# Vision attention: the products that subtract the maxima read 64 rows, mostly zeros, instead of 2

## What was changed

The ones products take all 64 rows of their side, of `ones2` (which is 1.0 in every row) and of `mt`. So that the sum stays the same, `mt` is set to zero once at the start of VectorE's program; later only rows 0, 1, 64 and 65 are written.

```diff
                     for r in sides:
-                        nc.tensor.matmul(S[n % 2][0:k, r, :], ones2[64 * r:64 * r + 2, 0:k], mt[64 * r:64 * r + 2, :], start=True, stop=False)
+                        nc.tensor.matmul(S[n % 2][0:k, r, :], ones2[64 * r:64 * r + 64, 0:k], mt[64 * r:64 * r + 64, :], start=True, stop=False)
                     for r in sides:
                         ins = nc.tensor.matmul(S[n % 2][0:k, r, :], keys[layer][64 * r:64 * r + 64, j * P:j * P + k],
                                                g[64 * r:64 * r + 64, hf, :], start=False, stop=True)
...
                     m.dve(dve, nc.vector.tensor_tensor(f, f, upd[:], ALU.add))
 
+                m.dve(dve, nc.vector.memset(mt[:], 0.0))
                 nc.vector.memset(ones2[:], 1.0).then_inc(ones_ready, 1)
```

## The computation

```python
image_embeds = bitnet_linear(vis, W_img, b_img)
fused = bitnet_linear(text_embeddings, W_txt, b_txt)
for Wa, ba in ((W_att0, b_att0), (W_att1, b_att1)):
    kv = bitnet_linear(image_embeds, Wa, ba)
    k = jnp.concatenate([kv, kv], axis=-1)
    scores = jnp.einsum('bse,bpe->bsp', fused, k) * inv_sqrt_e
    attn = jax.nn.softmax(scores, axis=-1)
    fused = fused + 0.1 * jnp.einsum('bsp,bpe->bse', attn, k)
```

## The kernel as it stood

| | before |
|---|---|
| median of 3 runs | 1819.65 us (1819.47 to 1821.35) |
| the profiled execution | 1818.4 us, span 1816.5 us |
| TensorE busy | 1693.7 us (93% of the span) |
| VectorE busy | 1485.9 us (82%) |
| ScalarE busy | 1218.5 us (67%) |
| GpSimd busy | 275.8 us (15%) |
| chain that ended last: L2535, L2547, L2513, L2533 | 6%, 4%, 3%, 2% of the span |
| granted TensorE clock, 1424 to 1673 us | 1.00 of full speed |

### Its profile

The page is one execution under the profiler, slowest core; times in us unless marked ns, Lnnn a source line. Parts: engine busy times, 40 slices in busy tenths (PEclk is TensorE's granted clock), DMA queues, the critical chain, the costliest instruction groups (busy, mean ns, idle before and its releaser), DMA issues. The chain is left out here.

```text
span 1816.5 us, 33401 instructions
## 1 busy us (share of the span) xinstructions
PE 1693.7 (93%) x13206; PEld 524.0 (29%) x13206; DVE 1485.9 (82%) x1822; ACT 1218.5 (67%) x2134; POOL 275.8 (15%) x218
## 2 busy tenths in 40 slices
PE   6989999999999999999999979998789999999698
PEld 3432222222222222222222233345322222222343
DVE  6789999999999999999999666876567777763645
ACT  3328999999999999999999975651442323233422
POOL 2300000000000000000000014208143433346000
PEclk9659999999999999999999989999889999999699
DMA  4104020020110200102200021111000000000000
GB/s 103 24 10 51 6 25 6 2 29 2 18 13 2 29 2 11 20 2 29 71 13 2 1 68 38 35 60 47 1 1 1 1 1 1 1 21 1 6 28 31
DMA packets 23717, 36.79 MB, mean 20 GB/s; under 512 B 6508, under 2 KB 18382, under 8 KB 22783
## 3 DMA queue, kind: packets, MB, share of 16 engines
q1 hardware_dynamic: 23560, 34.65, 10.1%
HBM read 22.55 MB, written 0.52 MB: 13 GB/s over the span
## 5 line engine op out<-in xcount | busy, mean ns | idle before, releaser
L1271 DVE TENSOR_REDUCE at_mx_sb<-ps 128x2 f32<-128x992 f32 (+1 forms) x832 | 922.3, 1181 | 19.0 <-PE ps L1068 16.7
L1257 ACT ACTIVATE ca_prob_sb<-ps 128x512 f32<-128x512 f32 x1632 | 883.4, 599 | 34.7 <-PE ps L1110 22.9
L1125 PE MATMUL ps<-ca_prob_sb,ca_vs_sb 128*32 128x256 f32 (+1 forms) x6320 | 527.2, 399 | 11.1 <-ACT ca_ao_sb L1209 7.3
L1068 PE MATMUL ps<-ca_ks_sb,ca_qs_sb 48*128 48x496 bf16 (+1 forms) x1664 | 323.2, 385 | 4.6 <-DVE at_mx_sb L1271 3.4
L1110 PE MATMUL ps<-ca_qs_sb,ca_ks_sb 50*128 50x512 bf16 x1632 | 316.1, 388 | 0.0
L2645 ACT ACTIVATE vl_prob_sb<-ps 128x1024 f32<-128x1024 f32 x104 | 104.7, 1006 | 228.4 <-PE ps L2535 220.2
L1125 PEld LDWEIGHTS ps<-ca_prob_sb,ca_vs_sb 128*32 128x32 f32 x6320 | 127.3, 108 | 339.2 <-ACT ca_prob_sb L1257 176.7
L1110 PEld LDWEIGHTS ps<-ca_qs_sb,ca_ks_sb 50*128 50x128 bf16 x1632 | 76.8, 93 | 328.0 <-ACT ca_prob_sb L1257 314.4
L2657 DVE TENSOR_REDUCE vl_mx_sb<-ps 128x2 f32<-128x1024 f32 (+1 forms) x112 | 125.9, 1143 | 52.6 <-PE ps L2513 52.6
L2759 POOL TENSOR_TENSOR vl_total_sb<-vl_total_sb,vl_prob_sb 128x512 f32<-128x512 f32 x96 | 139.3, 1451 | 173.4 <-ACT vl_prob_sb L2645 173.4
L446 POOL PARTITION_ALL_REDUCE im_wsc_sb<-is_sums_sb x1 | 0.5, 491 | 910.1 <-DVE is_sums_sb L439 910.1
(11 more groups left out here) (505 smaller groups left out, 1388.6 us busy)
## 6 DMA issues: line engine op xcount, KB each, us to landing
ca_ks_sb<-im_work_sb SPq DMA_DIRECT2D x14, 306.0 KB
mi_weights_sb<-m_w SPq DMA_DIRECT2D x16, 256.0 KB, 3.1
ca_ks_sb<-im_work_sb SPq DMA_DIRECT2D x14, 204.0 KB
im_work_sb<-ctx_T SPq DMA_DIRECT2D x1, 2401.5 KB, 13.4
mi_even_sb<-c_even SPq DMA_DIRECT2D x1, 2048.0 KB, 10.1
mi_anchors_sb<-c_odd SPq DMA_DIRECT2D x1, 2048.0 KB, 7.9
mi_anchors_sb<-c_odd_back SPq DMA_DIRECT2D x1, 2048.0 KB, 8.0
ca_ao_sb<-ctx_rows SPq DMA_DIRECT2D x3, 576.0 KB, 12.1
```

The lines of the kernel that those rows point to most:

```text
L1068: ins = nc.tensor.matmul(A[s % 2][:, h, 0:width], x.qs[64 * h:64 * h + SPLIT_ROWS, g, hf * HALF + qt * P:hf * HALF + (qt + 1) * P], x.ks[g ...
L1125: ins = nc.tensor.matmul(PV[32 * k:32 * k + 32, cols], vs[:, v:v + 32], x.prob[:, (n0 + 2 * (t % 2) + h) % PROBS, cols], start=t < 2 and p ...
L1257: nc.scalar.activation(x.prob[:, n % PROBS, :], score_bank(u, e), ACT.Exp, scale=scale).then_inc(probs, 1)
L1271: nc.vector.tensor_reduce(mx[:, u % 2].rearrange("p (h t) c -> p h t c", h=2)[:, :, qt, c:c + 1], A[s % 2][:, :, 0:width], AX.X, ALU.max). ...
```

## Timing with the edit

Faster: a run takes 0.73% less time than it did.

| | before | after |
|---|---|---|
| median of 6 runs | 1819.56 us (1815.01 to 1821.35) | 1807.51 us (1801.81 to 1810.66) |
| the profiled execution | 1818.4 us, span 1816.5 us | 1801.94 us, span 1800.2 us |
| TensorE busy | 1693.7 us | 1671.8 us |

The ratio after to before is 0.9927, 95% interval [0.9911, 0.9944]: 12.1 us by the medians. The profiled execution of after lies at the fast end of its runs; the first maxima are copied into `mt` at times between 1341.3 and 1348.6 us of the span in the eight traces of this document, all through the stages ahead of the steps.

A forecast was written before the change was run, and what follows sets the result against it. The prediction took TensorE to bound the time where the change acts; 20.8 us from the steps and 2.7 us from tick-to-ones seams made 23.5 us, about 1796 us, weighed with less favourable cases into 1799 us, range 1791 to 1814.

The forecast's parts named there:

- two weight loads of 0.10 us: From ones to scores and at the scores' second side: both loads hidden afterwards, 104 steps x (0.10 + 0.10) = 20.8 us.
- one of 0.09 us: From the last tick pair to the ones pair: a weight load not hidden, 30 seams x 0.09 = 2.7 us.
- The feared case: Loads of the four-byte scores stay exposed whatever the height: only the 2.7 us come, about 1817 us.
- the sum of 23.5 us: All seams together: 20.8 us from the steps and 2.7 us from tick to ones, giving about 1796 us.
- The step that missed: Where the change acts, TensorE bounds the time, so what a step saves on TensorE shortens the span.
- the maxima join the chain: In the units before the last, VectorE's maxima join the chain, but the ones and score products stay on it.
- The central time: Whole kernel: the cases weighed into 1799 us; chances 0.85 faster, 0.12 the same, 0.03 slower.
- one hidden load of two: At the scores, only one of the step's two loads is hidden: 1806.5 us.
- The memset: 128x512 in two bytes, once at the start, where VectorE waits anyway; strongest opposite case, with taller loads: 2 us more, 1822 us.

## Review

### Why the prediction was right at the seams and too large in its sum

**The main cause.** The change took 12.1 us off 1819.56 us because the ones products, which write minus the maximum into PSUM, now have a height that lets the weight loads of the scores behind them run early; the number of rows as such does nothing. Before, these loads started with the scores, 0.32 us after the ones (1641.37 and 1641.69 us). With 64 rows they started together with the ones (both at 1624.44 us) and the scores 0.23 us later, and a step in the last unit fell from 2.39 to 2.19 us. With 32 rows a side in place of 64 the kernel took 1820.04 us, as before the change (ratio 0.9994, interval 0.9982 to 1.0006), and the step 2.38 us; with 34 rows it took 1806.23 us (0.9923, 0.9903 to 0.9942), and the step 2.19 us. The Trainium skill, page "TensorEngine Tiling (Array Packing)", section "Key Properties", says that changing the tiling mode drains TensorE, while moving to another tile does not; its section "Available Configurations" lists modes of 32, 64 and 128 rows. The runs agree with this if a product takes the lowest of these heights that holds its rows: 2 and 32 rows behave alike, 34 and 64 behave alike, and between the two lie 0.20 us a step. What the traces show at such a change is a weight load that starts late.

**The size at the seams was right.** The prediction said that two weight loads of 0.10 us after the change of height would be hidden in each step, one ahead of the scores and one ahead of their second side, and one of 0.09 us between the last tick (the products that compute approximate scores for the maxima) and the ones. From ones to scores went from 0.32 to 0.23 us, the first score passes from 0.70 to 0.59 us, tick to ones from 0.31 to 0.22 us. The feared case, that loads of four-byte weights stay exposed whatever the height, did not come. The second side of the scores is missing in the last step of each unit, which the sum of 23.5 us left out; that is 0.4 us.

**The step that missed: that what a step saves on TensorE shortens the span everywhere.** That was true for the 26 steps of the last unit (5.1 us of 5.2). In the three units with ticks, 18.3 us were to be saved on TensorE and 7.5 us reached the time; TensorE's wait for VectorE's maxima rose from 10.3 to 20.1 us. The missing 10.8 us are the sum of three parts.

- About 7.5 us went in the 72 ordinary steps. The prediction saw that the maxima join the chain, and that ones and scores stay on it, but did not count how many of them are in the loop that would take over. Before, the chain held two ones and scores groups in two steps and took 7.36 us. After, it is a loop of two maxima, an addition or another tick, and only one group of value, ones and scores: 7.17 us. The second group overlaps with VectorE, so of the 0.49 us that two such steps save on TensorE only 0.19 us reached the time.
- About 5.0 us went where VectorE adds the result of a unit to the queries, in the seventh and eighth step of the second and third unit: 0.98 us was to be gained there, and they became 4.0 us longer. TensorE came to its wait sooner, VectorE's addition of the result (L2702) took 1.75 us instead of 0.69 beside an addition of GpSimd, and the wait grew from 1.25 to 2.81 us; in the third unit the granted clock was 0.50 (1.2 of 2.4 GHz) after it. The prediction had no term for this stretch.
- The first two steps gave 1.75 us more than counted, since the granted clock, 0.50 there in both kernels, was back at 1.00 sooner. The prediction had no term for that either, and it is luck that it made up for part of the loss.

**Shown by taking VectorE's work down.** With half the columns in the maxima of units 1 to 3, 2 rows gave 1806.29 us, with TensorE alone on the chain of two ticked steps, 6.83 us long. With 64 rows, the same halving and half the width of VectorE's additions in the ticked units it was 1784.62 us, also with TensorE alone on that chain, 6.36 us long: 0.47 us less for a count of 0.49. The kernels stand 21.7 us apart, near the 23.5 us that the prediction summed, but this nearness holds about 1.8 us of the clock in the first two steps and a loss of about 2.0 us where the result is added, which nearly cancel. With the halved maxima alone the two forms stood only 13.2 us apart, since the addition grew to 1.66 us and kept VectorE on the chain. Moving the addition behind the second maximum gave nothing (1807.7 us), because ticks and maxima then alternate in their single PSUM slot at 7.13 us for two steps. A second slot, and a kernel with 2 rows that also has the halved additions, were not tried.

**The central time.** 1799 us was a weighting that leaned on the full sum; 1807.5 us lies near the 1806.5 us that the prediction gave for one hidden load of two, but not for that reason: both loads are hidden. The memset cost nothing visible: it is there in the kernel with 32 rows, which took the time of before.

### What to carry to other kernels

Where small products are woven between others on TensorE, look at the distance between starts at each seam, and compare it with a seam of equal shapes. About 0.10 us more, with a PEld row that starts only with its product, marked each load behind a change of height here. Zero rows removed it for nothing: the ones products took 0.39 us with 2, 32, 34 and 64 rows. Before summing such savings, write down every loop that closes within a few per cent of the one shown, and count how often the cheaper piece is in it: here the chain held it twice and the loop behind it once, at nearly the same length. Then look for the places where the engine already waits for a long serial piece of another engine. More than half of the saving in the stages with ticks became waiting at these two kinds of place.

### What the runs showed of the hardware

The cost changes between 32 and 34 rows: 0.19 us a step for two rows that hold zeros.

The granted clock came back sooner with the taller ones products. After the first copy into `mt` it stayed at 0.50 until 8.0 to 8.5 us behind the copy in the three kernels with 2 or 32 rows, and until 4.0 to 5.5 us behind it in the five with 34 or 64. The second step of the first unit took 4.45 us in the three, and 2.71 to 3.29 us in the five. Why is not shown.

VectorE's addition of the same 128x512 tile takes between 0.68 and 1.75 us. With halved maxima and 64 rows it ran beside GpSimd's addition nearly from its start:

```profile
1552.77 1.26 POOL L2760 TENSOR_TENSOR vl_total_sb<-vl_total_sb,vl_prob_sb 128x512 f32<-128x512 f32 x1 [1.89 <-ACT vl_prob_sb L2645]
1552.92 1.66 DVE L2680 TENSOR_TENSOR vl_total_sb<-vl_total_sb,vl_prob_sb 128x512 f32<-128x512 f32 x1
```

In the changed kernel GpSimd's addition had begun earlier (VectorE's began at 1577.21 us and took 1.14 us), or was nearly over:

```profile
1576.53 1.27 POOL L2760 TENSOR_TENSOR vl_total_sb<-vl_total_sb,vl_prob_sb 128x512 f32<-128x512 f32 x1 [2.03 <-ACT vl_prob_sb L2645]
...
1581.54 0.68 DVE L2680 TENSOR_TENSOR vl_total_sb<-vl_total_sb,vl_prob_sb 128x512 f32<-128x512 f32 x1
```

An addition that overlaps with GpSimd's by 1.11 us takes 1.66 us, one that overlaps by 0.59 us takes 1.14 us, and the last one shown, with 0.13 us of overlap (GpSimd's ran from 1580.40 to 1581.67), takes 0.68 us. Half the width helps little against this: with 1.13 us of overlap the 128x256 addition took 1.40 us. Which of the two starts first matters: before the change VectorE's addition of the result started at 1449.44 us and took 0.69 us, and GpSimd's, 0.20 us behind it, took 1.61 us instead of 1.26. So shortening the work ahead of an addition can lengthen the addition. That the overlap is the cause is read from these rows and was not tested by a run of its own.
